# Another sequence of small copies on ScalarE and VectorE ahead of a split in a fused FFN kernel

**Trace summary.** One profiled execution on the slowest core, in us unless ns is written; L12 is line 12 of the kernel. 1 busy time (PEld: TensorE's weight loads), 2 busy tenths in 40 slices (PEclk: granted clock), 3 DMA queues, 4 the chain that ended last, 5 costly groups with the idle time before them and its releaser, 6 DMA issues.

```text
span 158.6 us, 2052 instructions; the slowest of 8 cores (155.6 to 158.6 us)
## 1 busy us (share of the span) xinstructions
PE 149.7 (94%) x750; PEld 92.5 (58%) x762; DVE 118.3 (75%) x223; ACT 63.7 (40%) x107; POOL 11.9 (8%) x12
## 2 busy tenths in 40 slices
PE   5999999983999999999999999999999999999991
PEld 1456466643465655674584485496478496685740
DVE  1176379998879798969999399769857879878411
ACT  3285745479857846410857603100500500502000
POOL 2000030000000000000060032041005000000000
PEclk9999999996599999999999999999999999999999
DMA  3999999999734989998989683170064046030303
GB/s 52 285 320 322 336 332 318 344 337 336 262 96 172 243 244 306 305 131 163 362 240 230 231 165 102 47 201 21 0 132 136 0 99 168 0 136 0 132 0 132
DMA packets 16346, 29.49 MB, mean 186 GB/s; under 512 B 1224, under 2 KB 9552, under 8 KB 16336
## 3 DMA queue, kind: packets, MB, share of 16 engines
q1 hardware_dynamic: 16336, 29.36, 63.6%
HBM read 25.16 MB, written 4.20 MB: 185 GB/s over the span
## 4 chain that ended last, share of the span: by engine, by line
PE 84%; DVE 9%; DMA 2%; ACT 2%; issue 1%; DVEq 0%
PE ps L878 22%; PE ps L999 9%; PE ps L943 9%; PE ps L948 9%; PE ps L1003 9%; PE ps L947 9%; PE ps L978 5%; PE ps L929 3%; PE ps L986 2%; DMA mlp_sb<-mlp 2%; PE ps L870 2%; DVE x_lo L564 2%; DVE a_lo L576 2%; PE ps L932 1%; DVE agg_sum L587 1%
## 5 line engine op out<-in xcount | busy, mean ns | idle before, releaser
L948 PE MATMUL ps<-b_lo,hg_hi 128*128 128x512 bf16 x64 | 24.1, 377 | 0.3
L947 PE MATMUL ps<-b_hi,hg_lo 128*128 128x512 bf16 x60 | 23.2, 387 | 0.0
L878 PE MATMUL ps<-a_lo,x_hi 128*128 128x512 bf16 x64 | 20.6, 388 | 0.2
L474 ACT ACTIVATE z_hi<-z 128x512 fp32r<-128x512 f32 x8 | 4.6, 622 | 38.6 <-DVE z L678 38.6
L878 PE MATMUL ps<-a_hi,x_lo 128*128 128x512 bf16 x59 | 19.8, 401 | 0.2
L878 PE MATMUL ps<-a_hi,x_hi 128*128 128x512 f32 x64 | 19.5, 441 | 0.0
L390 POOL TENSOR_TENSOR xb<-xb,bias_bc 128x1024 f32<-128x1024 f32 x4 | 9.6, 2405 | 87.6 <-DVE xb L654 87.6
L999 PE MATMUL ps<-q_hi,z_hi 128*128 128x512 f32 x64 | 15.8, 399 | 0.0
L943 PE MATMUL ps<-b_hi,hg_hi 128*128 128x512 f32 x64 | 15.7, 398 | 0.0
L1003 PE MATMUL ps<-q_hi,z_lo 128*128 128x512 bf16 x61 | 14.4, 387 | 0.2
L878 PEld LDWEIGHTS ps<-a_hi,x_hi 128*128 128x128 f32 x64 | 12.7, 205 | 3.2 <-ACT x_hi L413 0.4
(11 more groups left out here) (129 smaller groups left out, 235.9 us busy)
## 6 DMA issues: line engine op xcount, KB each, us to landing
raw<-q SPq DMA_DIRECT2D x8, 512.0 KB, 9.3
slot<-xa SPq DMA_DIRECT2D x7, 512.0 KB, 10.2
slot<-an SPq DMA_DIRECT2D x4, 512.0 KB, 16.7
slot<-b SPq DMA_DIRECT2D x4, 512.0 KB, 18.2
raw<-an SPq DMA_DIRECT2D x4, 512.0 KB, 10.4
raw<-b SPq DMA_DIRECT2D x4, 512.0 KB, 4.6
xb<-x SPq DMA_DIRECT2D x4, 512.0 KB, 9.3
x_phases<-x_ph SPq DMA_DIRECT2D x4, 512.0 KB, 3.8
```

The lines of the kernel that those rows point to most:

```text
L878: return pe.matmul(ps[:, bank, :], w, v, start=(first and part == 0), stop=(final and part == 2))
L947: pe.matmul(ps[:, X1[t][h], :], upper(hg_lo[:, c, ts]), upper(b_hi[:, c, hs]), start=False, stop=False)
L948: return pe.matmul(ps[:, X1[t][h], :], upper(hg_hi[:, c, ts]), b_lo[:, c, hs], start=False, stop=(c == JC - 1))
```

**Old kernel.**

| | before |
|---|---|
| time, median of 3 runs | 160.73 us (160.01 to 161.84) |
| profiled execution, its own time | 160.37 us |
| span of its slowest core (4) | 158.6 us |
| spans of cores 0 to 7 | 156.7, 158.5, 157.3, 156.1, 158.6, 157.2, 155.6, 158.3 us |
| mean granted clock of cores 0 to 7 | 0.989, 0.978, 0.989, 1.000, 0.978, 0.989, 0.999, 0.989 |
| TensorE busy on core 4 | 149.7 us (94%) |
| VectorE busy | 118.3 us (75%) |
| ScalarE busy | 63.7 us (40%) |
| DMA, mean over the span | 186 GB/s |

**Reference program.**

```python
# x: (64, 64, 1024), cond_128: (64, 128); float32
# L0_cond: a small MLP gives each batch element 8 softmax weights att;
#          they mix 8 kernels of 64x64 and 8 biases
agg_w = einsum('bk,koi->boi', att, weight);  agg_b = att @ bias_k
u = einsum('boi,bih->boh', agg_w, x) + agg_b[:, :, None]
# L0_ffn: 64 experts of rank 16, top 16 of them per row
scores = u @ Wr.T;  G = softmax over the 16 largest, else 0
h = einsum('nd,krd->nkr', u, A)
x = x + einsum('nkr,kdr->nd', h * G[:, :, None], B) * 2
# L1: grouped convolution of 9 taps, + ctx + bias, then a product with int weights
z = conv(x, weight, groups=4, padding=4) + ctx + fside
x = x + (z @ (qw * sw).T + bias)
```

**Modification.** The calls stand in another order on ScalarE and VectorE; none is added or taken away. On ScalarE sc_t moves from behind row_sum(2) and agg_lead(3) to behind row_sum(1) and ahead of a_lead(6); bias_hi moves behind a_lead(2), row_sum(0) ahead of agg_lead(1), agg_lead(2) and agg_lead(3) back, row_sum(3) back. On VectorE bias_lo moves from ahead of a_rest(0) to behind a_rest(4), agg_rest(2) and agg_rest(3) back, a_rest(6) ahead of rsw, and p_rest(0, 0) and p_rest(0, 1) behind s_pre and a_rest(7).

```diff
@@ scalar
             act.activation(ones_r[:, :], ones[:, :], ACT.Copy).then_inc(ones_r_sb, 1)
-            act.wait_ge(bias_terms_sb, 1)
-            act.activation(bias_hi[:, :, :], bias_terms[:, :, :], ACT.Copy).then_inc(bias_hi_sb, 1)
             a_lead(0)
             a_lead(1)
             a_lead(2)
+            act.wait_ge(bias_terms_sb, 1)
+            act.activation(bias_hi[:, :, :], bias_terms[:, :, :], ACT.Copy).then_inc(bias_hi_sb, 1)
             agg_lead(0)
             a_lead(3)
             a_lead(4)
+            row_sum(0)
             agg_lead(1)
             a_lead(5)
-            row_sum(0)
-            agg_lead(2)
             row_sum(1)
-            a_lead(6)
-            row_sum(2)
-            agg_lead(3)
             act.wait_ge(sc_t_ps, 1)
             act.activation(sc_t[:, :], ps[:, SC_T, :], ACT.Copy).then_inc(sc_t_sb, 1)
-            row_sum(3)
+            a_lead(6)
+            agg_lead(2)
+            row_sum(2)
             a_lead(7)
-            for t in range(T):
-                p_lead(0, t)
+            p_lead(0, 0)
+            p_lead(0, 1)
+            agg_lead(3)
+            p_lead(0, 2)
+            p_lead(0, 3)
             act.wait_ge(agg_b_ps, 1)
             act.activation(agg_b[:, :, :].rearrange("p t n -> p (t n)"), ps[:, AGG_B, :], ACT.Copy).then_inc(agg_b_sb, 1)
+            row_sum(3)
             b_lead(0)
@@ vector
             mix_terms(1)
-            dve.wait_ge(bias_hi_sb, 1)
-            dve.tensor_tensor(bias_lo[:, :, :], bias_terms[:, :, :], bias_hi[:, :, :].bitcast(f32), ALU.subtract).then_inc(bias_lo_sb, 1)
             a_rest(0)
...
             mix_terms(3)
             a_rest(4)
-            agg_rest(2)
+            dve.wait_ge(bias_hi_sb, 1)
+            dve.tensor_tensor(bias_lo[:, :, :], bias_terms[:, :, :], bias_hi[:, :, :].bitcast(f32), ALU.subtract).then_inc(bias_lo_sb, 1)
             mix_sum(3)
             a_rest(5)
+            agg_rest(2)
+            a_rest(6)
             dve.tensor_reduce(rsw[:, :], wr_raw[:, :, :].rearrange("p c k -> p k c"), AX.X, ALU.add).then_inc(rsw_sb, 1)
-            a_rest(6)
-            agg_rest(3)
-            p_rest(0, 0)
-            p_rest(0, 1)
             dve.wait_ge(s_pre_ps, 1)
             dve.tensor_reduce(s_pre[:, :, :], ps[:, SC_T, :].rearrange("p (t u k) -> p t k u", u=2, k=KX), AX.X, ALU.add).then_inc(s_pre_sb, 1)
             a_rest(7)
+            p_rest(0, 0)
+            p_rest(0, 1)
+            agg_rest(3)
             p_rest(0, 2)
             p_rest(0, 3)
```

**After the run.** The kernel now needs 2.9% less time.

| | before | after |
|---|---|---|
| time, median of 4 runs | 160.37 us (159.96 to 161.84) | 155.95 us (155.84 to 156.17) |
| ratio, 95% interval | | 0.971 (0.9644 to 0.9776) |
| profiled execution, its own time | 160.37 us | 156.17 us |
| span, slowest to fastest core | 158.6 to 155.6 us | 154.4 to 152.8 us |
| mean granted clock, lowest core | 0.978 | 0.995 |

The change makes the kernel 2.9% faster. All eight cores end sooner, the ones that had been slow by most: core 4 goes from 158.6 to 153.9 us, core 3, whose clock had stayed full, from 156.1 to 153.8. The spread between cores shrinks from 3.0 to 1.6 us.

What follows compares the result with a forecast made beforehand. TensorE should bound this stretch but pauses for sc_t. Pause 3.0 less a new wait of 0.5, plus 2.5 of clock, saves 5.0 on slow cores; 160.7 - 5.0 + 0.5 for later waits is 156.2 us, range 154.6 to 158.6.

Steps and rivals of the forecast that it cites:

- sc_t is done before slice 7 ends: On ScalarE: sc_t copied by about 33.5 us, ahead of slice 7's end at about 35.15, so TensorE's 2.98 us pause goes.
- bias_lo is in time behind a_rest(4): On VectorE: bias_lo, reached after a_rest(4) at 34.9 to 35.5 us, is ready in time.
- s_pre becomes the next wait, near 39.4 us: On VectorE: s_pre ends near 39.4 us instead of 41.95 and is TensorE's next candidate for a wait.
- The new wait is 0.5 us: TensorE at full clock reaches s_pre at about 38.9 us and waits about 0.5, leaving 2.5 saved of the 3.0 pause.
- The low clock costs the slowest cores 2.5 us and goes with the pause: Behind TensorE's pause on the slowest cores: the clock falls from 1.00 to 0.50, costing 2.5 to 3.0 us; 2.5 counted saved.
- The cores that kept the clock gain 2.5 us: Cores at full clock, such as 3 and 6, save only 2.5 us of pause and come to a span near 153.6.
- 0.5 us are lost to waits that turn up later: Behind this stretch, to the kernel's end: 0.5 us taken off the gain for later waits; nearly all else reaches the end.
- Slower if row_sum(1) waits for its transfer: On ScalarE: row_sum(1) ahead of sc_t waits for a late transfer, moving sc_t back about 1.5 us: 162.5 us; slower's chance 0.04.

**Why the prediction was right, and which term was off.**

The forecast was 156.2 us; measured are 155.95. The main cause: TensorE no longer stands still for 2.98 us between slice 7 and the transposes of sc_t, because ScalarE copies sc_t at 32.6 instead of 37.4 us, and the pause doesn't come back at the next wait, because VectorE reduces s_pre ahead of p_rest instead of behind it. On core 4 the products with s_pre start 4.77 us sooner. Of that, 2.09 us are pause (2.98 less 0.89 that is left), and the remaining 2.68 us are the clock, which had been at 0.50 for 5.9 us behind the pause. On the metric, the slowest core's time, the clock's share is smaller: filling the pause of the kernel before took 1.8 us off it, of the 4.4 that the change takes.

- *sc_t is done before slice 7 ends.* Right. Forecast by 33.5 us, measured 33.2, though the calls between agg_w(1) and sc_t were miscounted: the forecast names two row sums and one agg_lead. By the diff one agg_lead, a_lead(5) and one row sum stay there, and two row sums, two agg_leads and a_lead(6) no longer do; row_sum(0) ran at 29.18 us, in time that ScalarE had spent waiting for agg_w. The move is needed: with only VectorE's calls reordered TensorE still waited 2.4 us for sc_t, and the kernel took 158.84 us (ratio 0.992).
- *bias_lo is in time behind a_rest(4).* Right, by about 0.1 us: it ended at 35.54, and its matmul started at 35.65.
- *s_pre becomes the next wait, near 39.4 us.* Right as to the place and the time (38.76 to 39.44). This step also says why one engine doesn't do: with only ScalarE's calls reordered the kernel took 160.39 us (1.003), with 2.35 us of wait for s_pre, and with sc_t alone moved 160.77 us (1.004), with 3.0 us. With only sc_t moved and agg_rest(3), p_rest(0, 0), p_rest(0, 1) put behind a_rest(7), all else as before, it took 156.02 us (0.975): these two places are, within the intervals, the whole change.
- *The new wait is 0.5 us.* This term was mis-sized: it measured 0.89. TensorE was there at 38.80, as forecast within 0.1, but it started at 39.69, not at 39.44 when s_pre ended: the chain of waits shows 0.24 us between the end of VectorE's instruction and TensorE's next matmul, which the sum had left out. The saved pause was thus 2.1 us and not 2.5.
- *The low clock costs the slowest cores 2.5 us and goes with the pause.* Right as to the cause, and near in size. It is 2.68 us on core 4 by the subtraction above; at the full clock TensorE would have waited 0.3 us for s_pre there, as it did on cores 3 and 6 of the kernel before, which leaves about 2.4. The proof is the kernel before with 12 matmuls without use in the pause: sc_t came no sooner, the clock stayed at 0.995 or more on every core, and it took 158.34 us (0.990), 1.8 us less. That is less than 2.4, since the slowest of its eight full-clock cores ended 156.5 to 157.1 us into the span, behind the two full-clock cores of before (155.6 and 156.1); where that spread comes from was not tried. What the clock can do to a gain is seen with only ScalarE's calls reordered: the pause was shorter (2.35 us), but on one of the slowest cores the clock was low for some 7 us of work instead of 5.9, and nothing was gained; filled with 8 matmuls in its new pause that kernel went from a ratio of 1.003 to 0.985 (160.39 to 157.53 us).
- *The cores that kept the clock gain 2.5 us.* Near: core 3 gained 2.3 us and core 6 1.7.
- *0.5 us are lost to waits that turn up later.* None was on core 4: 4.77 us won by 40 us into the span are 4.7 us at its end. This error offset the one in the wait.
- *Slower if row_sum(1) waits for its transfer.* It did not: it ran from 31.59 us with no idle time ahead of it.

So the mechanism was right, and the closeness of the sum is in part luck. It took 4.5 us off 160.7, the median at hand then; the four runs have a median of 160.37, and the change took 4.4 off that. Core 4 gained more, 4.7, but another core, which ends at 154.4 us, is now the slowest.

In the profiled executions the clock was at 0.50 behind pauses of 2.35 to 3.0 us, on three to six of eight cores, and at 1.00 behind one of 0.89. The Trainium skill says in "TensorE: Matmul & The Clock Gate", section "HAM oscillation — how this bites in real kernels", that waits of TensorE let its clock fall back, so that the work behind them starts at the low rate; this case's traces agree, and here it took shorter waits than the 3 to 5 us for DMA of that page's example.

**What to carry to other kernels.**

When an engine stands still for a semaphore, list the next two or three waits in its program too, and when each would be met if the first were gone; moving one small copy forward can just move the pause to the next one (3.0 us here, all of it), and the cure may be on a second engine. Price a pause of TensorE in its length and in the clock behind it, per core: the slowest core is the metric, and a reordering that helps only the cores that keep their clock reads as no change (160.39 us against 160.16 here). Matmuls without use in the pause are a quick test of which share is the clock's.

**What the runs showed of the hardware.**

A pause of nearly the same length let the clock fall on some cores and not on others. In the profiled executions six of eight cores had a lower mean clock (under 0.99) with 3.0 us of pause, at either place, six with a 2.35 us pause behind the first half of `rest_of(0)` (only ScalarE's calls reordered), three with 2.4 us right behind slice 7 (only VectorE's); none was under 0.995 with 0.9 us or with the pause filled. A shorter pause didn't always mean a shorter time at the low clock either: behind 2.35 us it lasted some 7 us on core 5, to 48 us into the span, and behind 2.98 us it lasted 5.9 us on core 4 of the kernel before. Why cores of one execution differ was not tried. Where the clock fell, matmuls of 128x512 started 0.43 us apart, from 45.35 to 45.78 us on core 5 with only ScalarE's calls reordered. "TensorE: Matmul & The Clock Gate" of the Trainium skill, section "Wait — 56ns, not 53.3ns?", gives 426.7 ns for 512 columns at the low clock, and the trace agrees.

The second thing is the 0.24 us between the end of a VectorE instruction and the first matmul that waited for it. It stands in the chain of waits of the kernel after as "issue", and again with ScalarE's calls reordered and 8 matmuls without use in the pause: s_pre ended at 40.48 us there, the rsw product started at 40.73. With only sc_t, agg_rest(3) and the two p_rest moved it was 0.26 us (38.84 to 39.10).
